# A fused LoRA and mixture layer: two transposes moved from TensorE to VectorE blocks, layer 2 in one piece

## The chip, the core and the metric

The kernel runs on one core of a Trainium2 chip. Its time is the device time of one execution in microseconds (us). The engines are named as in the profile: PE is TensorE (PEld its weight loads), DVE is VectorE, ACT is ScalarE, POOL is GpSimd, SP is SyncE, which here issues every DMA. Work is ordered between engines by semaphores alone.

## The reference, cut to what matters

1024 tokens x (8 batches of 128) with 512 features pass through two layers. Everything is fp32.

```python
# layer 1: base product plus rank-16 adapters of the best 2 of 8 experts
logits = x @ Wr.T + 5.0 * one_hot(itok)
gates = two best logits, softmax over the two, 0 elsewhere        # [n, 8]
y = x @ W.T + 2.0 * einsum(x @ A[e].T, gates, B[e])
# layer 2: all experts, weights cut at a learned threshold
p = softmax(y @ W_gate.T)
w = relu(p - sigmoid(y @ W_thr.T + b_thr) / 8);  w = w / sum(w)
out = x + y @ W_base.T + b_base + 2.0 * einsum(y @ A2[e].T, w, B2[e])
```

## The kernel before

The kernel never forms y. It multiplies the weights first: F = M1T beside (W times M2T, plus the identity for the residual), where M1T holds layer 1's narrow columns (128 adapter columns "ER", 8 gate logits) and M2T layer 2's narrow columns (N2 = 138: adapters, gates, threshold) and its 512 wide ones. Then x times F gives per token both layers' narrow values (`x_narrow`, 274 columns, copied by ACT into `xn`) and the wide output part (`out_x`, 512 columns). What layer 1's adapters add is hg (the adapter values times gates) times G, where G = B1 times M2T: `y2` = xn's second part + hg times G_narrow, and in the output hg times G. Layer 2's adapters add hw times B2T.

For fp32 accuracy each large product is three passes over operands split in a high part (cast to fp32r) and a low part (the rest): hi x hi, hi x lo, lo x hi. `three` lists them and `product` issues them. The high part is cast by ACT, the low part is made on DVE by `minus`.

The tokens form T = 8 tiles of 128; a group is GROUP = 4 tiles. hg and hw are computed with tokens on partitions, but as left operand of a product they are needed with their 128 adapter columns on partitions, so they are transposed:

- hg: `layer1_gates(g)` on DVE, 21 small steps that wait for each other by `link`, then PE transposes four tiles against an identity matrix into a PSUM bank (`transpose_hg`, line 422), ACT copies that bank to `hgT` and casts it to `hgT_hi`, DVE makes `hgT_lo`.
- y2 of a group: eight fp32 matmuls (line 452; each tile counts as two), DVE adds xn (`y2_sum`), `layer2_shift`, ACT's exponential, `layer2_gates`, hw, and the same transpose for hw (`transpose_hw`).
- An output tile is complete after `out_x` (12 matmuls) and `out_lora` (3 with hgT, 3 with hwT). DVE adds the bias (`out_sum`), and SP stores the tile. The last tile is handled in two halves of 256 columns in two banks.

The order on each engine is written out by hand. PE's has out_x tiles between the steps of layer 1 and 2 of the two groups, so that it has work while DVE and ACT run the gate chains. PSUM's eight banks: four to seven, then zero and one, are a ring of six for the output; two and three hold G and then the transposes; zero and one hold xn and y2 before they join the ring.

Of the kernel before, what the change touches and what calls it, by code (L numbers as in the profile page):

```python
# [25 lines left out]
ALU = mybir.AluOpType  # L26
# [7 lines left out]
P = 128  # L34
# [9 lines left out]
def adaln_ffn_kernel(nc, xT, itok, W, M1T, M2T, B1, B2T, b_base, b_thr, out):  # L44
    CHUNKS, _, K, CT = xT.shape
    _, Q, D = W.shape
    O = out.shape[1]
# [8 lines left out]
    PAIR = 2  # L56
# [14 lines left out]
    with ctx:  # L71
# [3 lines left out]
        def sem(name):  # L75
# [14 lines left out]
        ident = sb("ident", [P, P])  # L90
# [42 lines left out]

        out_sb = xT_sb[:, :, :].rearrange("p k n -> p (k n)").rearrange("p (t o) -> p t o", o=O)
# [22 lines left out]
        f_mm, xn_mm, g_mm, y2_mm, out_mm, hg_T, hw_T = map(sem, (  # L157
            "f_mm", "xn_mm", "g_mm", "y2_mm", "out_mm", "hg_T", "hw_T"))

        m2_hi, m1_hi, x_hi, f_hi, xn_sc, gn_sc, g_hi, hg_sc, hg_hi, hw_hi, exp1, exp2 = map(sem, (  # L160
            "m2_hi", "m1_hi", "x_hi", "f_hi", "xn_sc", "gn_sc", "g_hi", "hg_sc", "hg_hi", "hw_hi", "exp1", "exp2"))
# [3 lines left out]
        gap_set, hg_set, y2_set, shift_set, hw_set, out_set, step_done = map(sem, (  # L165
            "gap_set", "hg_set", "y2_set", "shift_set", "hw_set", "out_set", "step_done"))

        ident_zero, ident_set, shifted_zero, shifted_set, iota_set, rank_set, b1_hi, b1_lo, b2_hi, b2_lo = map(sem, (
            "ident_zero", "ident_set", "shifted_zero", "shifted_set", "iota_set", "rank_set", "b1_hi", "b1_lo", "b2_hi", "b2_lo"))
# [50 lines left out]
        def _(pool):  # L220
# [25 lines left out]
        def _(act):  # L246
# [49 lines left out]
            def exp_shifted(g):  # L296

                act.wait_ge(shift_set, 2 * (g + 1))
                nc.scalar.activation(ex[:, g * GROUP:(g + 1) * GROUP, :], shifted[:, g * GROUP:(g + 1) * GROUP, :],
                                     ACT.Exp).then_inc(exp2, 1)  # L300

            def hwT_copy(g):

                act.wait_ge(hw_T, g + 1)
                copy(hwT_hi[:, group_tok(g)], bank[TR_BANK[g]][:, :]).then_inc(hw_hi, 1)
# [25 lines left out]
        def _(pe):  # L331
# [88 lines left out]
            def transpose_group(h, g):  # L420
                for i in range(GROUP):
                    last = nc.tensor.transpose(bank[TR_BANK[g]][:, i * P:(i + 1) * P], h[:, g * GROUP + i, :], ident[:, :])  # L422
                return last

            def transpose_hg(g):

                pe.wait_ge(hg_set, g + 1)
                if g == 0:
                    pe.wait_ge(ident_set, 1)

                pe.wait_ge(g_lo, g + 1)
                transpose_group(hg, g).then_inc(hg_T, 1)

            def transpose_hw(g):

                pe.wait_ge(hw_set, g + 1)

                pe.wait_ge(hg_lo, g + 1)
                transpose_group(hw, g).then_inc(hw_T, 1)

            def y2_group(g):

                pe.wait_ge(gn_sc, 1)
                pe.wait_ge(hg_sc, g + 1)
                for j in range(g * GROUP // PAIR, (g + 1) * GROUP // PAIR):

                    if j < 2:
                        pe.wait_ge(xn_sc, T - 1 + j)
                    else:
                        pe.wait_ge(y2_set, j - 1)  # L450
                    for i in range(PAIR):
                        last = nc.tensor.matmul(bank[Y2_BANK[j % 2]][:, i * N2:(i + 1) * N2],  # L452
                                                hgT[:, tok(PAIR * j + i)], G_narrow[:, :], start=True, stop=True)
                    last.then_inc(y2_mm, 1)

            def out_x(t):

                if t < K:  # L460
                    pe.wait_ge(f_lo, 2 * K)
                elif t < RING:
                    pe.wait_ge(y2_set, T // PAIR - RING + 1 + t)
                else:
                    pe.wait_ge(out_set, t - RING + 1)
                if t < T - 1:
                    parts = [(bank[OUT_BANK[t % RING]][:, :], slice(NX, NF))]
                else:

                    pe.wait_ge(hw_lo, 1)  # L470
                    parts = [(bank[HALF_BANK[h]][:, 0:HALF], slice(NX + h * HALF, NX + (h + 1) * HALF)) for h in range(2)]
                for dst, cols in parts:
                    terms = []
                    for k in range(K):
                        terms += three(xT_hi[:, k, tok(t)], xT_lo[:, k, tok(t)], F_hi[:, k, cols], F_lo[:, k, cols])
                    product(dst, terms, last=False)

            def lora(dst, t, cols):

                product(dst,  # L480
                        three(hgT_hi[:, tok(t)], hgT_lo[:, tok(t)], G_hi[:, cols], G_lo[:, cols])
                        + three(hwT_hi[:, tok(t)], hwT_lo[:, tok(t)], B2T_hi[:, cols], B2T_lo[:, cols]),
                        first=False).then_inc(out_mm, 1)

            def out_lora(t):
                if t == 0:
                    pe.wait_ge(b2_lo, 1)

                pe.wait_ge(hw_lo, t // GROUP + 1)
                if t < T - 1:  # L490
                    lora(bank[OUT_BANK[t % RING]][:, :], t, slice(0, O))
                else:
                    for h in range(2):
                        lora(bank[HALF_BANK[h]][:, 0:HALF], t, slice(h * HALF, (h + 1) * HALF))

            for t in range(GROUP):
                x_narrow(t)

            pe.wait_ge(b1_lo, 1)
            for (a, b), n in zip(PART, G_BANK):
# [260 lines left out]
```

## Time and profile before

| | |
|---|---|
| time, median of 3 runs | 76.69 us (76.56 to 76.85) |
| time of the profiled execution | 76.21 us |
| its span, first to last instruction | 74.4 us |
| PE busy | 71.0 us, 95% |
| DVE busy | 42.6 us, 57% |
| ACT busy | 19.7 us, 27% |
| POOL busy | 6.1 us, 8% |
| granted TensorE clock | 1.00 |
| DMA, mean over the span | 104 GB/s |

The span is counted from the first to the last instruction of the core; the 1.8 us by which the execution's time exceeds it lie around it. Busy times of PE overlap: a matmul's record is longer than the distance to the next one's start, so distances between starts are the better price of an instruction there. The rows on which the argument rests are shown further below, numbered in groups.

### The profile page before, as it was taken

To read this page: it belongs to the slowest core of one execution; us is meant where nothing else is said; L and a number is where in the kernel's file an instruction comes from. 1 tells how busy PE (TensorE), PEld (TensorE's weight loads), DVE (VectorE), ACT (ScalarE), POOL (GpSimd) and SP (SyncE) were. 2 spreads that over 40 slices of the span, in tenths; PEclk is the share of its full clock that TensorE was granted. 3 is DMA by queue.
4 is the path that set the end of the run, shared out by engine and by line. 5 is a ranking of instruction groups with operands and counts; after the bars stand their busy time and mean duration, and the time that the engine had idled before them with its cause. 6 is when DMAs were issued, how large, how long until landed. Compare 5 with 4: busy or idle time off the path is not lost.

```text
span 74.4 us, 1154 instructions
## 1 busy us (share of the span) xinstructions
PE 71.0 (95%) x428; PEld 64.1 (86%) x428; DVE 42.6 (57%) x122; ACT 19.7 (27%) x43; POOL 6.1 (8%) x13
## 2 busy tenths in 40 slices
PE   5999999999999999999999999999999999999950
PEld 5599999999999999999898889888888888998840
DVE  2182799967834988930889559828816120303560
ACT  6220666619359304233510330030030000000000
POOL 2400000002993000000000000000000000000000
PEclk9999999999999999999999999999999999999999
DMA  0899999999000000000000000000030321030364
GB/s 7 247 296 320 348 370 379 349 337 313 24 0 0 0 0 0 4 9 0 0 0 0 0 0 0 0 0 9 0 137 4 141 84 57 0 141 0 141 259 164
DMA packets 6100, 7.70 MB, mean 104 GB/s; under 512 B 720, under 2 KB 4048, under 8 KB 6096
## 3 DMA queue, kind: packets, MB, share of 16 engines
q1 hardware_dynamic: 6096, 7.65, 31.0%
q8 instruction: 3, 0.05, 0.3%
q14 instruction: 1, 0.01, 0.0%
HBM read 5.55 MB, written 2.10 MB: 103 GB/s over the span
## 4 chain that ended last, share of the span: by engine, by line
PE 95%; DVE 1%; issue 0%
PE bank L335 66%; PE bank L350 20%; PE bank L357 3%; PE bank L452 3%; PE bank L422 2%; PE bank L345 2%; DVE xT_sb L711 1%
## 5 line engine op out<-in xcount | busy, mean ns | idle before, releaser
L335 PE MATMUL bank<-F_hi,xT_hi 128*128 128x274 f32 (+2 forms) x68 | 23.1, 339 | 0.0
L335 PE MATMUL bank<-F_lo,xT_hi 128*128 128x274 f32 (+2 forms) x68 | 22.5, 332 | 0.0
L335 PE MATMUL bank<-F_hi,xT_lo 128*128 128x274 f32 (+2 forms) x68 | 22.5, 332 | 0.0
L335 PEld LDWEIGHTS bank<-F_hi,xT_lo 128*128 128x128 f32 x68 | 12.8, 189 | 1.2
L335 PEld LDWEIGHTS bank<-F_lo,xT_hi 128*128 128x128 f32 x68 | 12.9, 189 | 1.0
L335 PEld LDWEIGHTS bank<-F_hi,xT_hi 128*128 128x128 f32 x68 | 12.8, 189 | 1.0
L685 DVE TENSOR_TENSOR xT_sb<-bank,b_sb 128x512 f32<-128x512 f32 x7 | 4.8, 690 | 10.9 <-PE bank L335 10.9
L350 PE MATMUL bank<-M2T_hi,W_lo 128*128 128x240 f32 (+1 forms) x32 | 9.2, 311 | 0.0
L350 PE MATMUL bank<-M2T_lo,W_hi 128*128 128x240 f32 (+1 forms) x32 | 8.6, 314 | 0.0
L541 DVE TENSOR_TENSOR xT_lo<-xT_sb,xT_hi 128x1024 fp32r<-128x1024 f32 x4 | 5.9, 1470 | 3.1 <-ACT xT_hi L251 3.0
L350 PE MATMUL bank<-M2T_hi,W_hi 128*128 128x240 f32 (+1 forms) x32 | 6.8, 331 | 0.0
L350 PEld LDWEIGHTS bank<-M2T_lo,W_hi 128*128 128x128 f32 x32 | 6.0, 195 | 0.0
L350 PEld LDWEIGHTS bank<-M2T_hi,W_lo 128*128 128x128 f32 x32 | 5.9, 189 | 0.0
L350 PEld LDWEIGHTS bank<-M2T_hi,W_hi 128*128 128x128 f32 x32 | 5.2, 197 | 0.4 <-issue 0.2
L541 DVE TENSOR_TENSOR M2T_lo<-M2T_sb,M2T_hi 128x240 fp32r<-128x240 f32 (+1 forms) x8 | 3.9, 493 | 1.9 <-ACT M2T_hi L251 1.9
L251 ACT CAST M2T_hi<-M2T_sb 128x240 fp32r<-128x240 f32 (+1 forms) x8 | 3.4, 463 | 5.7 <-DMA M2T_sb<-in_M2T_dram 5.7
L251 ACT COPY xn<-bank 128x274 f32<-128x274 f32 x8 | 3.1, 391 | 6.6 <-PE bank L335 6.6
L251 ACT CAST xT_hi<-xT_sb 128x1024 fp32r<-128x1024 f32 x4 | 4.2, 1061 | 1.3 <-DMA xT_sb<-in_xT_dram 1.3
L251 ACT CAST hwT_hi<-bank 128x512 fp32r<-128x512 f32 x2 | 1.2, 586 | 11.0 <-PE bank L422 11.0
L541 DVE TENSOR_TENSOR F_lo<-bank,F_hi 128x240 fp32r<-128x240 f32 (+1 forms) x8 | 3.4, 488 | 0.8 <-ACT F_hi L251 0.8
L251 ACT CAST F_hi<-bank 128x240 fp32r<-128x240 f32 (+1 forms) x8 | 3.2, 447 | 1.7 <-PE bank L350 1.7
L335 PE MATMUL bank<-G_lo,hgT_hi 128*128 128x512 f32 (+1 forms) x9 | 3.3, 368 | 0.0
(94 smaller groups left out, 92.6 us busy)
## 6 DMA issues: line engine op xcount, KB each, us to landing
xT_sb<-in_xT_dram SPq DMA_DIRECT2D x4, 512.0 KB, 7.6
out_dram<-xT_sb SPq DMA_DIRECT2D x7, 256.0 KB, 2.0
M2T_sb<-in_M2T_dram SPq DMA_DIRECT2D x3, 325.0 KB, 4.9
W_sb<-in_W_dram SPq DMA_DIRECT2D x3, 256.0 KB, 4.5
M1T_sb<-in_M1T_dram SPq DMA_DIRECT2D x1, 272.0 KB, 6.4
W_sb<-in_W_dram SPq DMA_DIRECT2D x2, 128.0 KB, 2.2
B_sb<-in_B_dram SPq DMA_DIRECT2D x1, 256.0 KB, 8.9
B2T_sb<-in_B2T_dram SPq DMA_DIRECT2D x1, 256.0 KB, 6.7
```

Source lines behind the costliest of these rows:

```text
L251: return nc.scalar.copy(dst, src)
L335: mm = nc.tensor.matmul(dst, lhsT, rhs, start=first and n == 0, stop=last and n == len(terms) - 1)
L345: nc.tensor.matmul(bank[0][:, 0:P], ones, ones, start=True, stop=True)
L350: return nc.tensor.matmul(bank[F_BANK[i][k]][:, 0:b - a], W_part[:, q, k * P:(k + 1) * P], M2T_part[:, q, a:b], start=False, stop=last)
L357: return nc.tensor.matmul(bank[F_BANK[i][k]][:, 0:b - a], shifted_ident[:, WIDE:WIDE + P], shifted_ident[:, from_col:from_col + b - a], st ...
L422: last = nc.tensor.transpose(bank[TR_BANK[g]][:, i * P:(i + 1) * P], h[:, g * GROUP + i, :], ident[:, :])
L452: last = nc.tensor.matmul(bank[Y2_BANK[j % 2]][:, i * N2:(i + 1) * N2], hgT[:, tok(PAIR * j + i)], G_narrow[:, :], start=True, stop=True)
L541: return nc.vector.tensor_tensor(lo, whole, hi.bitcast(F32), ALU.subtract)
L685: nc.vector.tensor_tensor(out_sb[:, t, :], bank[OUT_BANK[t % RING]][:, :], b_sb[:, :], ALU.add).then_inc(out_set, 1)
L711: nc.vector.tensor_tensor(out_sb[:, T - 1, half], bank[HALF_BANK[h]][:, 0:HALF], b_sb[:, half], ALU.add).then_inc(out_set, 1)
```

## The change

hg and hw no longer go through PE and PSUM. DVE transposes them in SBUF in blocks of 32 partitions by 32 columns. One instruction takes one block of each of the four tiles of a group (32 partitions x 128 elements), reads it from partition quarter i and writes it to quarter j. 16 such instructions make a group, 64 the whole. ACT casts the high parts from SBUF. The identity matrix for the transposes is gone.

Layer 2 runs once for all eight tiles rather than once for each group: y2 is three, three and two tiles in banks 0, 1 and 2, added in three steps, followed by one shift, one exponential and one set of gates of double width. Only the product hw, its transposes, cast and subtraction stay in groups of four.

With the transposes' two banks free, eight banks hold the output: every tile but the last half has a bank of its own. PE first computes out_x for four tiles, then y2, then out_x for tiles 4 to 6 and the first half of tile 7; then the parts with hg (`lora_g`) and those with hw (`lora_b`) separately. The second half of tile 7 (`out_x_half(1)`) reuses tile 0's bank after out_sum(0). On DVE the low parts of F's second piece, x_low(3) and "spoken" are ordered anew.

```diff
-    PAIR = 2
+    TRIPLE = 3
+    SQ = 32
...
+        hwT = W_sb[:, :, :].rearrange("p q d -> p (q d)")[:, 0:T * P]
+        hgT_tiles = hgT[:, :].rearrange("p (t n) -> p t n", n=P)
+        hwT_tiles = hwT.rearrange("p (t n) -> p t n", n=P)
...
-        TR_BANK = [2, 3]
-        Y2_BANK = [0, 1]
-        OUT_BANK = [4, 5, 6, 7, 0, 1]
-        RING = len(OUT_BANK)
+        Y2_BANK = [0, 1, 2]
+        OUT_BANK = [4, 5, 6, 7, 3, 0, 1]
         HALF = O // 2
-        HALF_BANK = [OUT_BANK[(T - 1) % RING], TR_BANK[0]]
+        HALF_BANK = [2, OUT_BANK[0]]
+        TRIPLES = [(t, min(t + TRIPLE, T)) for t in range(0, T, TRIPLE)]
...
-            nc.gpsimd.memset(ident[:, :], 0.0).then_inc(ident_zero, 1)
-            pool.wait_ge(ident_zero, 1)
-            nc.gpsimd.affine_select(out=ident[:, :], in_=ident[:, :], compare_op=ALU.not_equal, fill=1.0,
-                                    base=0, pattern=[[-1, P]], channel_multiplier=1).then_inc(ident_set, 1)
...
-            def hgT_copy(g):
-
-                act.wait_ge(hg_T, g + 1)
-                copy(hgT[:, group_tok(g)], bank[TR_BANK[g]][:, :]).then_inc(hg_sc, 1)
-                copy(hgT_hi[:, group_tok(g)], bank[TR_BANK[g]][:, :]).then_inc(hg_hi, 1)
+            def hgT_high(g):
+
+                act.wait_ge(hgT_set, BLOCKS * (g + 1))
+                copy(hgT_hi[:, group_tok(g)], hgT[:, group_tok(g)]).then_inc(hg_hi, 1)
...
+            def exp_shifted():
+
+                act.wait_ge(shift_set, 2)
+                nc.scalar.activation(ex[:, :, :], shifted[:, :, :], ACT.Exp).then_inc(exp2, 1)
+
+            def hwT_high(g):
+
+                act.wait_ge(hwT_set, BLOCKS * (g + 1))
+                copy(hwT_hi[:, group_tok(g)], hwT[:, group_tok(g)]).then_inc(hw_hi, 1)
...
-            hgT_copy(0)
+            hgT_high(0)
             exp_gap(1)
-            hgT_copy(1)
-            exp_shifted(0)
-            hwT_copy(0)
-            exp_shifted(1)
-            hwT_copy(1)
+            hgT_high(1)
+            exp_shifted()
+            for g in range(2):
+                hwT_high(g)
...
+            def y2_all():
 
                 pe.wait_ge(gn_sc, 1)
-                pe.wait_ge(hg_sc, g + 1)
-                for j in range(g * GROUP // PAIR, (g + 1) * GROUP // PAIR):
-
-                    if j < 2:
-                        pe.wait_ge(xn_sc, T - 1 + j)
+                pe.wait_ge(hgT_set, BLOCKS * T // GROUP)
+                for n, (a, b) in zip(Y2_BANK, TRIPLES):
+                    if n < 2:
+                        pe.wait_ge(xn_sc, T - 1 + n)
                     else:
-                        pe.wait_ge(y2_set, j - 1)
-                    for i in range(PAIR):
-                        last = nc.tensor.matmul(bank[Y2_BANK[j % 2]][:, i * N2:(i + 1) * N2],
-                                                hgT[:, tok(PAIR * j + i)], G_narrow[:, :], start=True, stop=True)
+                        pe.wait_ge(g_lo, 1)
+                    for t in range(a, b):
+                        last = nc.tensor.matmul(bank[n][:, (t - a) * N2:(t - a + 1) * N2], hgT[:, tok(t)],
+                                                G_narrow[:, :], start=True, stop=True)
                     last.then_inc(y2_mm, 1)
+            def x_part(dst, t, cols):
+                terms = []
+                for k in range(K):
+                    terms += three(xT_hi[:, k, tok(t)], xT_lo[:, k, tok(t)], F_hi[:, k, cols], F_lo[:, k, cols])
+                product(dst, terms, last=False)
...
+                if t == 0:
                     pe.wait_ge(f_lo, 2 * K)
-                elif t < RING:
-                    pe.wait_ge(y2_set, T // PAIR - RING + 1 + t)
+                elif OUT_BANK[t] == G_BANK[1]:
+                    pe.wait_ge(g_lo, 2)
+                elif OUT_BANK[t] in Y2_BANK:
+                    pe.wait_ge(y2_set, Y2_BANK.index(OUT_BANK[t]) + 1)
+                x_part(bank[OUT_BANK[t]][:, :], t, slice(NX, NF))
+
+            def out_x_half(h):
+
+                if h == 0:
+                    pe.wait_ge(y2_set, len(TRIPLES))
                 else:
...
+                    pe.wait_ge(out_set, 1)
+                x_part(bank[HALF_BANK[h]][:, 0:HALF], T - 1, slice(NX + h * HALF, NX + (h + 1) * HALF))
+
+            def lora_g(dst, t, cols):
+
+                pe.wait_ge(g_lo, 2)
+                pe.wait_ge(hg_lo, t // GROUP + 1)
+                product(dst, three(hgT_hi[:, tok(t)], hgT_lo[:, tok(t)], G_hi[:, cols], G_lo[:, cols]),
+                        first=False, last=False)
+
+            def lora_b(dst, t, cols):
+
+                pe.wait_ge(b2_lo, 1)
+                pe.wait_ge(hw_lo, t // GROUP + 1)
+                product(dst, three(hwT_hi[:, tok(t)], hwT_lo[:, tok(t)], B2T_hi[:, cols], B2T_lo[:, cols]),
                         first=False).then_inc(out_mm, 1)
...
-            transpose_hg(0)
-            out_x(0)
-            y2_group(0)
-            out_x(1)
-            transpose_hg(1)
-            out_x(2)
-            y2_group(1)
-            out_x(3)
-            transpose_hw(0)
-            out_x(4)
-            out_lora(0)
-            out_lora(1)
-            transpose_hw(1)
-            for t in range(5, T):
+            for t in range(GROUP):
                 out_x(t)
-                out_lora(t - 3)
-            for t in range(T - 3, T):
-                out_lora(t)
+            y2_all()
+            for t in range(GROUP, T - 1):
+                out_x(t)
+            out_x_half(0)
+            for t in range(GROUP):
+                lora_g(*whole(t))
+            for t in range(GROUP):
+                lora_b(*whole(t))
+            for t in range(GROUP, T - 1):
+                lora_g(*whole(t))
+            out_x_half(1)
+            for t in range(GROUP, T - 1):
+                lora_b(*whole(t))
+            for h in range(2):
+                lora_g(*half_of_last(h))
+                lora_b(*half_of_last(h))
...
-            f_low(0)
-
-            for c in range(2, CHUNKS):
-                x_low(c)
-            f_low(1)
-
+            for k in range(K):
+                f_low(0, k)
+
+            x_low(2)
             dve.wait_ge(ld_itok, 16)
             dve.wait_ge(iota_set, 1)
             link(nc.vector.tensor_tensor(spoken[:, :, :], over_experts(itok_sb[:, :]), expert[:, :, :], ALU.is_equal))
+            for k in range(K):
+                if k == 2:
+                    x_low(3)
+                f_low(1, k)
+
+            def transpose_group(dst_tiles, src, g, done):
+
+                tiles = slice(g * GROUP, (g + 1) * GROUP)
+                for i in range(0, P, SQ):
+                    for j in range(0, P, SQ):
+                        nc.vector.transpose(dst_tiles[j:j + SQ, tiles, i:i + SQ],
+                                            src[i:i + SQ, tiles, j:j + SQ]).then_inc(done, 1)
...
+                link(nc.vector.tensor_tensor(hg[:, s, :].rearrange("p t (e r) -> p t e r", e=E),
+                                             xn[:, s, 0:ER].rearrange("p t (e r) -> p t e r", e=E),
+                                             over_rank(g1[:, s, :]), ALU.mult))
+                transpose_group(hgT_tiles, hg, g, hgT_set)
...
+            def y2_sum(n):
+
+                a, b = TRIPLES[n]
+                dve.wait_ge(y2_mm, n + 1)
+                nc.vector.tensor_tensor(y2[:, a:b, :],
+                                        bank[Y2_BANK[n]][:, 0:(b - a) * N2].rearrange("p (i c) -> p i c", i=b - a),
+                                        xn[:, a:b, N1:NX], ALU.add).then_inc(y2_set, 1)
...
+            def layer2_shift():
+
+                s = slice(0, T)
+                dve.wait_ge(ld_bthr, 16)
+                dve.wait_ge(y2_set, len(TRIPLES))
...
+            def layer2_gates():
+
+                s = slice(0, T)
+                dve.wait_ge(exp2, 1)
...
+            def hw_group(g):
+
+                s = slice(g * GROUP, (g + 1) * GROUP)
+                link(nc.vector.tensor_tensor(hw[:, s, :].rearrange("p t (e r) -> p t e r", e=E),
+                                             y2[:, s, 0:ER].rearrange("p t (e r) -> p t e r", e=E),
+                                             over_rank(g2[:, s, :]), ALU.mult))
+                transpose_group(hwT_tiles, hw, g, hwT_set)
...
             layer1_gates(1)
             hgT_low(0)
-            y2_sum(0)
-            layer2_shift(0)
-            layer2_gates(0)
+            for n in range(len(TRIPLES)):
+                y2_sum(n)
+            layer2_shift()
             hgT_low(1)
-            y2_sum(1)
-            layer2_shift(1)
+            layer2_gates()
+            hw_group(0)
             hwT_low(0)
-            layer2_gates(1)
+            hw_group(1)
             dve.wait_ge(ld_b, 16)
             out_sum(0)
             hwT_low(1)
```

## Rows read from the trace of the kernel before

**Rows 1.** Head of the page: busy time and share; granted clock in 40 slices
```profile
span 74.4 us, 1154 instructions
...
PE 71.0 (95%) x428; PEld 64.1 (86%) x428; DVE 42.6 (57%) x122; ACT 19.7 (27%) x43; POOL 6.1 (8%) x13
...
PEclk9999999999999999999999999999999999999999
```

**Rows 2.** Chain that ended last, in order: start, us, what
```profile
34.78 0.43 PE bank L422 x4
35.21 2.78 PE bank L335 x12
...
49.09 5.52 PE bank L335 x24
```

**Rows 3.** Timeline, PE: start us, duration us, instruction
```profile
34.61 0.60 PE L422 MATMUL bank<-ident,hg 128*128 128x128 f32 x4
...
37.83 1.10 PE L452 MATMUL bank<-G_narrow,hgT 128*128 128x138 f32 x8
38.68 0.48 PE L335 MATMUL bank<-F_hi,xT_hi 128*128 128x512 f32 x1
...
63.20 0.28 PE L335 MATMUL bank<-F_hi,xT_hi 128*128 128x256 f32 x1
...
66.06 0.39 PE L335 MATMUL bank<-G_hi,hgT_hi 128*128 128x512 f32 x1
...
71.50 0.28 PE L335 MATMUL bank<-B2T_hi,hwT_lo 128*128 128x256 f32 x1
```

**Rows 4.** Timeline, DVE, low parts and first gate chain
```profile
23.40 1.23 DVE L541 TENSOR_TENSOR xT_lo<-xT_sb,xT_hi 128x1024 fp32r<-128x1024 f32 x1 [2.27 <-ACT xT_hi L251]
24.55 2.05 DVE L541 TENSOR_TENSOR F_lo<-bank,F_hi 128x410 fp32r<-128x410 f32 x4
...
26.77 0.19 DVE L600 SCALAR_TENSOR_TENSOR logit<-spoken,xn 128x32 f32<-128x32 f32 x1
26.99 0.19 DVE L602 TENSOR_REDUCE top<-logit 128x4 f32<-128x32 f32 x1
...
30.83 0.69 DVE L625 TENSOR_TENSOR hg<-xn,g 128x512 f32<-128x512 f32 x1
31.44 0.75 DVE L541 TENSOR_TENSOR G_lo<-bank,G_hi 128x102 fp32r<-128x102 f32 x2
35.23 0.19 DVE L600 SCALAR_TENSOR_TENSOR logit<-spoken,xn 128x32 f32<-128x32 f32 x1 [3.05 <-ACT xn L251]
```

**Rows 5.** Timeline, ACT: fourth xn copy, first hwT cast
```profile
25.09 0.39 ACT L251 COPY xn<-bank 128x274 f32<-128x274 f32 x1 [0.63 <-PE bank L335]
...
49.13 0.59 ACT L251 CAST hwT_hi<-bank 128x512 fp32r<-128x512 f32 x1 [5.73 <-PE bank L422]
```

**Rows 6.** Timeline, DVE, y2 and first layer-2 gates
```profile
39.90 0.68 DVE L541 TENSOR_TENSOR hgT_lo<-bank,hgT_hi 128x512 fp32r<-128x512 f32 x1
40.50 0.79 DVE L642 TENSOR_TENSOR y<-bank,xn 128x276 f32<-128x276 f32 x2
41.39 0.19 DVE L652 TENSOR_REDUCE top<-y 128x4 f32<-128x32 f32 x1
...
41.95 0.18 DVE L657 TENSOR_TENSOR shifted<-y,top 128x32 f32<-128x32 f32 x1
43.43 0.17 DVE L664 TENSOR_SCALAR den<-ex 128x4 f32<-128x4 f32 x1 [1.29 <-ACT ex L299]
...
45.48 0.69 DVE L678 TENSOR_TENSOR hw<-y,g 128x512 f32<-128x512 f32 x1
```

**Rows 7.** Groups of instructions, DVE: count, busy us, mean ns
```profile
L565 DVE CAST W_hi<-W_sb 128x512 fp32r<-128x512 f32 x3 | 1.3, 423 | 0.0
```

**Rows 8.** Window 72 to 73 us: busy by engine, clock, DMA share, GB/s
```profile
72.00:73.00 1.00, 0.00 (x0) 0.00 (x0) 0.24 (x1) 0.00 (x0) 0.00 (x0) 1.00 1.00 361
```

**Rows 9.** Timeline, SyncE's queue: the stores of the output
```profile
54.25 15.99 SPq L208 DMA_DIRECT2D out_dram<-xT_sb  x6
```

More of the change, by code:

```diff
@@ L155, in adaln_ffn_kernel @@
         stored = sem("stored")
[L157 to L161, printed above, removed]
+        f_mm, xn_mm, g_mm, y2_mm, out_mm = map(sem, ("f_mm", "xn_mm", "g_mm", "y2_mm", "out_mm"))
+        m2_hi, m1_hi, x_hi, f_hi, xn_sc, gn_sc, g_hi, hg_hi, hw_hi, exp1, exp2 = map(sem, (
+            "m2_hi", "m1_hi", "x_hi", "f_hi", "xn_sc", "gn_sc", "g_hi", "hg_hi", "hw_hi", "exp1", "exp2"))
         w_hi, w_lo, m2_lo, m1_lo, x_lo, f_lo, g_lo, hg_lo, hw_lo = map(sem, (
             "w_hi", "w_lo", "m2_lo", "m1_lo", "x_lo", "f_lo", "g_lo", "hg_lo", "hw_lo"))
[L165 to L169, printed above, removed]
+        gap_set, hgT_set, y2_set, shift_set, hwT_set, out_set, step_done = map(sem, (
+            "gap_set", "hgT_set", "y2_set", "shift_set", "hwT_set", "out_set", "step_done"))
+        shifted_zero, shifted_set, iota_set, rank_set, b1_hi, b1_lo, b2_hi, b2_lo = map(sem, (
+            "shifted_zero", "shifted_set", "iota_set", "rank_set", "b1_hi", "b1_lo", "b2_hi", "b2_lo"))
+        BLOCKS = (P // SQ) ** 2
         def tok(t):
@@ L418, in x_narrow @@
                 last.then_inc(xn_mm, 1)
[L420 to L432, printed above, removed]
@@ L466, in out_x @@
[L466 to L476, printed above, removed]
@@ L478, in lora @@
[L478 to L482, printed above, removed]
-                        first=False).then_inc(out_mm, 1)
[L485 to L494, printed above, removed]
+                elif OUT_BANK[t] == G_BANK[1]:
+                    pe.wait_ge(g_lo, 2)
+                elif OUT_BANK[t] in Y2_BANK:
+                    pe.wait_ge(y2_set, Y2_BANK.index(OUT_BANK[t]) + 1)
@@ new lines, in lora_b, with whole, half_of_last @@
+            def lora_b(dst, t, cols):
+                pe.wait_ge(b2_lo, 1)
+                pe.wait_ge(hw_lo, t // GROUP + 1)
+                product(dst, three(hwT_hi[:, tok(t)], hwT_lo[:, tok(t)], B2T_hi[:, cols], B2T_lo[:, cols]),
+                        first=False).then_inc(out_mm, 1)
+            def whole(t):
+                return bank[OUT_BANK[t]][:, :], t, slice(0, O)
+            def half_of_last(h):
+                return bank[HALF_BANK[h]][:, 0:HALF], T - 1, slice(h * HALF, (h + 1) * HALF)
@@ L573, in x_low, with f_low @@
                 minus(xT_lo[:, :, chunk_tok(c)], xT_sb[:, :, chunk_tok(c)], xT_hi[:, :, chunk_tok(c)]).then_inc(x_lo, 1)
-            def f_low(i):
+            def f_low(i, k):
                 a, b = PART[i]
-                for k in range(K):
-                    dve.wait_ge(f_hi, i * K + k + 1)
-                    minus(F_lo[:, k, N1 + a:N1 + b], bank[F_BANK[i][k]][:, 0:b - a],
-                          F_hi[:, k, N1 + a:N1 + b]).then_inc(f_lo, 1)
+                dve.wait_ge(f_hi, i * K + k + 1)
+                minus(F_lo[:, k, N1 + a:N1 + b], bank[F_BANK[i][k]][:, 0:b - a],
+                      F_hi[:, k, N1 + a:N1 + b]).then_inc(f_lo, 1)
             x_low(0)
@@ L629, in hgT_low @@
+                transpose_group(hgT_tiles, hg, g, hgT_set)
             def hgT_low(g):
                 dve.wait_ge(hg_hi, g + 1)
-                minus(hgT_lo[:, group_tok(g)], bank[TR_BANK[g]][:, :], hgT_hi[:, group_tok(g)]).then_inc(hg_lo, 1)
+                minus(hgT_lo[:, group_tok(g)], hgT[:, group_tok(g)], hgT_hi[:, group_tok(g)]).then_inc(hg_lo, 1)
             def hwT_low(g):
                 dve.wait_ge(hw_hi, g + 1)
-                minus(hwT_lo[:, group_tok(g)], bank[TR_BANK[g]][:, :], hwT_hi[:, group_tok(g)]).then_inc(hw_lo, 1)
@@ L637, in y2_sum @@
-            def y2_sum(g):
-                for j in range(g * GROUP // PAIR, (g + 1) * GROUP // PAIR):
-                    pair = slice(PAIR * j, PAIR * (j + 1))
-                    dve.wait_ge(y2_mm, j + 1)
-                    nc.vector.tensor_tensor(y2[:, pair, :],
-                                            bank[Y2_BANK[j % 2]][:, 0:PAIR * N2].rearrange("p (i c) -> p i c", i=PAIR),
-                                            xn[:, pair, N1:NX], ALU.add).then_inc(y2_set, 1)
-            def layer2_shift(g):
-                s = slice(g * GROUP, (g + 1) * GROUP)
-                if g == 0:
-                    dve.wait_ge(ld_bthr, 16)
-                dve.wait_ge(y2_set, (g + 1) * GROUP // PAIR)
+                minus(hwT_lo[:, group_tok(g)], hwT[:, group_tok(g)], hwT_hi[:, group_tok(g)]).then_inc(hw_lo, 1)
```

26 lines of the change are left out of this document (1 added, 25 removed).

## The prediction, made before the change was run

> **What bounds the kernel now.** I read the head of the page first: it gives TensorE (PE) 95% of the span [rows 1]. The chain of waits, read next, ends in the same place. From the first matmul to the end it runs on PE and nowhere stops for another engine, through transposes, the fp32 matmuls of y2 and the main products, and only the last sum and store follow it [rows 2]. So every PE microsecond removed is a microsecond gained, as long as no other engine becomes late. Then I read PE's timeline for the prices, and VectorE's (DVE) and ScalarE's (ACT) around the two gate chains to see how late each can become [rows 3 to 6]. The last views are for the stores at the end [rows 8, 9].
>
> **What goes from PE.** Four groups of four transposes stand in the chain at 0.43 or 0.44 us each [rows 2]: together 1.75. The 0.60 busy in the timeline is mostly overlap [rows 3], so the chain's figure counts. The eight y2 matmuls of one group take 38.68 - 37.83 = 0.85 us plus about 0.09 for the slower change back [rows 3]. All sixteen at once take 1.70 + 0.09 = 1.79, against 1.88 in two groups: 0.09 less. All other products stay, only in another order. The gain on PE would be 1.84 us if it never waited. Laid out: PE leaves the narrow products at 34.61, four output tiles at 2.78 [rows 2] bring it to 45.73, where y2 must begin. From there: y2 1.79, three tiles 8.34, a half tile 1.43 (24 half-width matmuls take 66.06 - 63.20 = 2.86 [rows 3]), four lora_g 2.73, four lora_b 2.73, three lora_g 2.05: 19.08 until out_x_half(1). After it 1.43 + 2.05 + 1.44 = 4.92. The end is 69.73 instead of 71.50 + 0.12 = 71.62 [rows 3]: 1.89, the same as 1.84 within the rounding of the pieces. (Two loras, twelve matmuls, are 5.52 - 2.78 = 2.74 [rows 2].)
>
> **What comes onto DVE.** 64 block transposes, 16 in each of four groups, each of 32 partitions by 128 elements. Everything hangs on t, the time from the start of one to the start of the next. The trace has no such instruction, so I bound it. Duration: 512 elements take 0.69, 32 elements 0.19 [rows 4], which is 1.04 ns an element and about 0.157 fixed; a one-input cast fits that too (0.423 for 512 at twice the rate) [rows 7]. For 128 that is 0.290. If a block has to be collected before its first row can leave, add 32 elements: 0.323. Spacing: two independent instructions start closer than one lasts (40.50 - 39.90 = 0.60 for one of 0.68, so 0.08 closer [rows 6]); two linked by a semaphore start farther apart (26.99 - 26.77 = 0.22 for 0.19, so 0.03 farther [rows 4]). Hence t lies between 0.21 and 0.36. No two neighbours in the trace write to different partitions, and here each block goes to another quarter than the one before. I take it that this costs the overlap: nearer to the linked row, with a middle duration of 0.305 and a gap of 0.01, **t = 0.315**.
>
> The Trainium skill ("VectorE: DVE Perf Modes", section "Two Vector instructions with no wait between them") states that an instruction whose output starts in another quadrant than the last is held until all earlier ones have finished. No row before tests it. By that rule t cannot be under the duration, and the gain is less than the full 1.84 us; without it the whole gain comes. The same page's section "The three transpose paths" lists 311 ns for a transpose of 128 columns, an estimate for this one, which with the rule would give t of 0.31 or a little more.
>
> **DVE's first chain.** The reordering helps. Two of the four later F_lo pieces and "spoken" move ahead of x_low(3), into the 2.27 us in which DVE sat idle before 23.40 [rows 4]. Behind it stay two pieces, at 2.05 / 4, about 0.49 apart. The logit step starts at 24.55 + 0.98 = 25.53 instead of 26.77; the fourth xn is in at 25.09 + 0.39 = 25.48 [rows 5], so it does not hold it. From logit to the product hg are 30.83 - 26.77 = 4.06 [rows 4], then 0.69 + 0.04: transposes begin at 30.32. After 16 t come both G_lo (0.67 till the next may start), layer1_gates(1) again 4.06 + 0.73, and 16 t more: hgT complete at 35.78 + 32 t. (The second gates once waited for xn until 35.23 [rows 4]; with t over 0.27 they no longer do.) PE's y2 starts some 0.19 later, a hop and a weight load. It waits if t is over 0.305; at 0.315 it waits **0.3 us**. On ACT, hgT_high(0) now waits for the transposes with exp_gap(1) queued behind it, but that is wanted only 1.8 us into the second gates. The removed hgT copies were on no path, nor was POOL's identity.
>
> **DVE's second chain**, counted from y2's first matmul Y. The last y2_sum ends at Y + 2.41 (16 matmuls, then 0.43 for two tiles). Then the shift (0.56 + 0.04 to the last of its operations, for eight tiles instead of four [rows 6]) and hgT_low(1) in the shadow of which the exponential runs: gates from Y + 3.78. They took 45.48 - 43.43 = 2.05 [rows 6]; six of them have 32 elements more, 0.2. Product hw of four tiles 0.73: transposes from Y + 6.77. After 16 t, DVE waits for ACT's cast (0.59 [rows 5], 0.67 with hops; behind that wait stands hw_group(1)), subtracts, 0.60, makes the second product, 0.73, and transposes again: free at Y + 8.77 + 32 t. Only now can it run out_sum(0), 0.69, although that bank has long been complete, and out_x_half(1) waits for just this bank: with 0.2 for the hop and load it can start at Y + 9.66 + 32 t. PE is there at Y + 19.08. So it waits if t is over 0.295; at 0.315, **0.66 us**. hw_lo(1) is not late: ready at Y + 8.25 + 16 t = Y + 13.3, wanted at Y + 14.3.
>
> **Sum.** With both waits PE's end is 45.73 + (32 t - 9.77) + 9.66 + 32 t + 4.92, so 50.54 + 64 t: 70.70 at 0.315, 0.92 before 71.62. **Stores:** the first store leaves not at 54.25 [rows 9] but after 65, so eight tiles are stored in the last 6 us. The engines moved 361 GB/s when full [rows 8], 0.73 us for a tile's 262 KB, and DVE delivers a tile every 0.60 to 0.69. By that the last piece meets a backlog of some 0.2 (bounds 0 and 0.6). Net gain 0.7 us of the profiled 76.21 (span 74.4 plus 1.8 around it). The median of the runs shown, 76.69, is 0.48 higher and I subtract from it: **76.0 us**.
>
> **Rivals.** (a) Blocks overlap like other independent instructions, t from 0.20 to 0.24. For it: every unlinked pair in the trace does. No wait on PE, all of 1.84: 74.8. (b) *Slower*: each block starts only a semaphore's distance after the end of a full-length one, t from 0.33 to 0.36. The place is the two waits on PE above, the price 64 ns for each ns of t. Even at t = 0.326 nothing is gained; at 0.345 the end is 72.62, with 0.2 for stores 1.2 us later than before: 77.9, and at 0.36 78.9. For it: 0.22 for 0.19 in every link of the gate chains. Against it: no semaphore is awaited between blocks. (c) An fp32 block goes at half rate, t of 0.42 or more, or is split into its tiles: over 82 us. Against it: DVE's fp32 operations here all go at one element a cycle or better.
>
> **How the numbers follow.** Forecast, t from 0.29 to 0.33: chance 0.45, own range 74.8 to 76.9. (a) 0.20, (b) 0.30, (c) 0.05. A measurement of this kernel tells about 0.5% from no change, 0.38 us. With the stores' 0.2, that means t under 0.320 is faster and over 0.332 slower. Of the forecast's 0.45 I put 0.29 under 0.320 and 0.14 in between, so faster is 0.49, same 0.14, slower 0.37. The range goes from just under (a), 74.6, to t = 0.35, 78.3, which leaves out (c) and the upper part of (b).
>
> **What would show it.** In the profile of the changed kernel: no transposes on PE; 64 short transposes on DVE whose spacing is t directly; logit near 25.5; a wait of PE on DVE before y2, near 45.7, and one before out_x_half(1), near 65; the first store after 65. If t is under 0.29 both waits are missing. The forecast goes wrong by t above all. Beyond that: a granted clock under 1.0 after these waits (before it is full throughout, with PE never idle [rows 1]), a longer backlog of stores, or a duration of ACT's cast from SBUF unlike the one from a bank.

## The result, and the profile after

The changed kernel took 78.82 us (median of 4 runs, 78.71 to 79.27), the kernel before 76.77 in the same session: a ratio of 1.026, 95% interval 1.022 to 1.030, so slower. Run again later (e1 below) it was 78.65 against 77.10, 1.019 (1.013 to 1.025). The forecast was 76.0, a gain.

The page of the profiled execution (78.71 us), head, granted clock, chain by engine, and the two groups of block transposes:

```profile
span 76.7 us, 1176 instructions
...
PE 70.6 (92%) x412; PEld 63.2 (82%) x412; DVE 60.2 (78%) x171; ACT 19.0 (25%) x40; POOL 5.6 (7%) x11
...
PEclk9999999999999999999999999999999999999999
...
PE 69%; DVE 22%; issue 3%; ACT 1%; DVEq 0%
...
L577 DVE STREAM_TRANSPOSE W_sb<-hw 32x128 f32<-32x128 f32 x32 | 9.7, 303 | 1.0
L577 DVE STREAM_TRANSPOSE hgT<-hg 32x128 f32<-32x128 f32 x32 | 9.7, 303 | 1.0
```

PE has less to do than before [rows 1], 70.6 instead of 71.0, in a span 2.3 us longer, and the chain is no longer all PE: 22% of it is VectorE. The 64 blocks are 32 + 32 instructions of 303 ns.

VectorE's timeline, from the first gates to the last sums:

```profile
26.34 0.18 DVE L584 SCALAR_TENSOR_TENSOR logit<-spoken,xn 128x32 f32<-128x32 f32 x1
...
30.39 0.69 DVE L609 TENSOR_TENSOR hg<-xn,g 128x512 f32<-128x512 f32 x1
31.11 5.32 DVE L577 STREAM_TRANSPOSE hgT<-hg 32x128 f32<-32x128 f32 x16
36.46 0.75 DVE L516 TENSOR_TENSOR G_lo<-bank,G_hi 128x102 fp32r<-128x102 f32 x2
...
41.90 5.31 DVE L577 STREAM_TRANSPOSE hgT<-hg 32x128 f32<-32x128 f32 x16
...
48.30 1.65 DVE L626 TENSOR_TENSOR y<-bank,xn 128x414 f32<-128x414 f32 x3 [0.36 <-PE bank L425]
...
54.42 5.32 DVE L577 STREAM_TRANSPOSE W_sb<-hw 32x128 f32<-32x128 f32 x16
60.42 0.69 DVE L516 TENSOR_TENSOR hwT_lo<-W_sb,hwT_hi 128x512 fp32r<-128x512 f32 x1 [0.69 <-ACT hwT_hi L249]
...
61.75 5.32 DVE L577 STREAM_TRANSPOSE W_sb<-hw 32x128 f32<-32x128 f32 x16
67.10 0.69 DVE L673 TENSOR_TENSOR xT_sb<-bank,b_sb 128x512 f32<-128x512 f32 x1
67.75 0.69 DVE L516 TENSOR_TENSOR hwT_lo<-W_sb,hwT_hi 128x512 fp32r<-128x512 f32 x1
68.36 4.00 DVE L673 TENSOR_TENSOR xT_sb<-bank,b_sb 128x512 f32<-128x512 f32 x6
```

Sixteen blocks take 5.32 us from the first start to the last end, so t = (5.32 - 0.30) / 15 = **0.334**, from one start to the next: each starts 0.03 after the one before has ended. The first gates answer to [rows 4], y2 and the second gates to [rows 6]. From the second set of transposes of hg, at 41.90, to the last whole tile VectorE idles for 0.36 and 0.69 us only: it is now the chain.

PE's timeline at its two waits and at its end, and the same waits from the view of who waited for whom (us in total, times, longest):

```profile
46.33 0.40 PE L330 MATMUL bank<-F_hi,xT_lo 128*128 128x512 f32 x1
47.31 2.12 PE L425 MATMUL bank<-G_narrow,hgT 128*128 128x138 f32 x16 [0.59 <-issue]
...
66.37 0.39 PE L330 MATMUL bank<-G_hi,hgT_lo 128*128 128x512 f32 x1
67.84 0.38 PE L330 MATMUL bank<-F_hi,xT_hi 128*128 128x256 f32 x1 [1.08 <-DVE xT_sb L673]
...
72.78 0.28 PE L330 MATMUL bank<-B2T_hi,hwT_lo 128*128 128x256 f32 x1
```

```profile
PE bank L330 <- DVE xT_sb L673: 1.1, 1, 1.1
...
PE bank L425 <- issue: 0.6, 1, 0.6
```

The first wait is the one before y2. It is put down as "issue", but hgT is complete at 41.90 + 5.31 = 47.21 and y2 starts at 47.31. The matmul before it started at 46.33 and the next could have followed at 46.56, so 0.75 is lost. In the same way the second costs 67.84 - 66.60 = 1.24, ending 0.05 after out_sum(0), which ran from 67.10 to 67.79. Behind each wait PE needs a little more: the second matmul starts 0.19 after the first instead of 0.12 in y2, and 0.22 instead of 0.12 in out_x_half(1), together 0.2.

The queue of SyncE, whose first row answers to [rows 9] (six stores from a loop, one and two written out), and two of its single rows:

```profile
67.99 5.12 SPq L211 DMA_DIRECT2D out_dram<-xT_sb  x6
73.32 0.36 SPq L213 DMA_DIRECT2D out_dram<-xT_sb  x1
73.73 0.94 SPq L217 DMA_DIRECT2D out_dram<-xT_sb  x2
```

```profile
71.01 0.34 SPq L211 DMA_DIRECT2D out_dram<-xT_sb  x1
```

```profile
71.89 0.34 SPq L211 DMA_DIRECT2D out_dram<-xT_sb  x1
```

The loop issues a store every 0.88 us, while the tiles come every 0.66 on average (six sums in 4.00 us). So the last half tile, summed at 73.52, is issued at about 74.2, 0.7 late, and the span ends 3.2 us after the last sum. Before, it ended 2.2 after.

**A part that is not the change.** The first matmuls of 240 columns run slowly until about 6.2: a pair of them (x2) every 0.43 us. In the profiled execution of before it was a pair every 0.22 already from 4.81 on, after the same work on PE. PE's timeline, after and then before:

```profile
4.94 0.63 PE L345 MATMUL bank<-M2T_hi,W_lo 128*128 128x240 f32 x2
5.37 0.63 PE L345 MATMUL bank<-M2T_hi,W_hi 128*128 128x240 f32 x2
5.79 0.63 PE L345 MATMUL bank<-M2T_lo,W_hi 128*128 128x240 f32 x2
```

```profile
4.81 0.39 PE L350 MATMUL bank<-M2T_hi,W_lo 128*128 128x240 f32 x2
5.03 0.39 PE L350 MATMUL bank<-M2T_hi,W_hi 128*128 128x240 f32 x2
```

This put the first narrow product at 19.57 instead of 18.78. The granted clock is 1.00 in both records. In the thirteen other traces of this study it came between 19.24 and 20.12, the kernel before with its stores written out among them (19.24). The slow pairs are one reason. They belong to neither kernel: e10, with the instructions of before, still has one at 5.36, and e3, with those of the changed kernel, is as fast at 4.83 as before was. The other reason is the loads. In e3 PE then waits 1.1 us for ScalarE's cast of M2T's third piece, for whose load ScalarE waited until 8.74 (in before until 7.40); e4 waits 1.2 in the same way for the second piece. Timeline of e10, timeline of e3, and who waited for whom in e3:

```profile
5.36 0.60 PE L350 MATMUL bank<-M2T_hi,W_hi 128*128 128x240 f32 x2
```

```profile
4.83 0.39 PE L345 MATMUL bank<-M2T_hi,W_lo 128*128 128x240 f32 x2
```

```profile
PE bank L345 <- ACT M2T_hi L249: 1.1, 1, 1.1
```

The execution of before that I had was an early one, as its 76.21 us against a median of 76.69 said. I therefore measure PE's progress from each kernel's own first narrow product:

| kernel | first narrow product | last sum ends, from there | from there to the end of the span | median us | ratio to before |
|---|---|---|---|---|---|
| before | 18.78 | 53.45 | 2.2 | | |
| changed | 19.57 | 53.95 | 3.2 | 78.82 | 1.026 |
| e1 changed again | 19.66 | 53.91 | 3.2 | 78.65 | 1.019 |
| e2 same quarter | 19.46 | 51.75 | 2.4 | 75.56 | 0.981 |
| e3 other loop outside | 20.12 | 53.93 | 3.2 | 79.08 | 1.023 |
| e4 sum between | 20.07 | 53.94 | 3.9 | 79.36 | 1.028 |
| e5 few stores | 19.66 | 53.92 | 2.6 | 78.13 | 1.016 |
| e6 all on PE | 19.71 | 53.56 | 2.4 | 77.43 | 1.009 |
| e7 hg on PE | 19.64 | 52.62 | 2.4 | 76.36 | 0.994 |
| e8 second hg on PE | 19.75 | 52.20 | 2.4 | 75.94 | 0.987 |
| e9 changed, stores written out | 19.52 | 54.33 | 2.2 | 77.87 | 1.009 |
| e10 before, stores written out | 19.24 | 53.46 | 2.2 | 77.17 | 1.001 |
| e11 e8, stores written out | 19.29 | 52.20 | 2.2 | 75.63 | 0.983 |
| e12 e11, half tile earlier | 19.57 | 52.17 | 2.2 | 75.50 | 0.977 |

Freed from that offset, the change costs 0.5 us up to the last sum and 1.0 us in the stores behind it, 1.5 in all. That is what e1 measured (78.65 - 77.10 = 1.55). The first session measured 2.05; the 0.5 between them is not explained. The two traces of the kernel before have the two earliest first narrow products, so the traces alone do not exclude that a part of the offset belongs to the kernel. The times speak against it: over the thirteen other rows the medians moved against before by 0.1 us more on average than the last sum and the tail together (from 0.2 less to 0.6 more), not by 0.8.

### The profile page after: what moved, and what is told of

It reads as the page before. It is cut to its first block, busy times and chain, and to the rows that moved or that the text cites. A ratio compares the mean times of both kernels' runs of the same rounds, so it can differ in the third digit from the quotient of the medians.

```text
span 76.7 us, 1176 instructions
## 1 busy us (share of the span) xinstructions
PE 70.6 (92%) x412; PEld 63.2 (82%) x412; DVE 60.2 (78%) x171; ACT 19.0 (25%) x40; POOL 5.6 (7%) x11
## 4 chain that ended last, share of the span: by engine, by line
PE 69%; DVE 22%; issue 3%; ACT 1%; DVEq 0%
PE bank L330 42%; PE bank L345 20%; DVE W_sb L577 12%; PE bank L352 3%; PE bank L425 2%; DVE hw L665 2%; PE bank L340 2%; DVE y L626 1%; DVE xT_sb L673 1%; DVE hwT_lo L516 1%; ACT hwT_hi L249 1%; DVE hgT_lo L516 1%; DVE xT_sb L699 1%; DVE rden L650 0%; DVE negated L636 0%
## 5 line engine op out<-in xcount | busy, mean ns | idle before, releaser
L577 DVE STREAM_TRANSPOSE W_sb<-hw 32x128 f32<-32x128 f32 x32 | 9.7, 303 | 1.0
L577 DVE STREAM_TRANSPOSE hgT<-hg 32x128 f32<-32x128 f32 x32 | 9.7, 303 | 1.0
L345 PE MATMUL bank<-M2T_lo,W_hi 128*128 128x240 f32 (+1 forms) x32 | 9.1, 329 | 0.0
L345 PEld LDWEIGHTS bank<-M2T_hi,W_lo 128*128 128x128 f32 x32 | 6.4, 206 | 0.0
L249 ACT CAST hwT_hi<-W_sb 128x512 fp32r<-128x512 f32 x2 | 1.2, 618 | 15.3 <-DVE W_sb L577 15.3
```

Of the source, the lines that this page charges most:

```text
L249: return nc.scalar.copy(dst, src)
L345: return nc.tensor.matmul(bank[F_BANK[i][k]][:, 0:b - a], W_part[:, q, k * P:(k + 1) * P], M2T_part[:, q, a:b], start=False, stop=last)
L577: nc.vector.transpose(dst_tiles[j:j + SQ, tiles, i:i + SQ], src[i:i + SQ, tiles, j:j + SQ]).then_inc(done, 1)
```

## The experiments

**e1, the changed kernel once more.**

> The changed kernel once more, unchanged, to see whether the 0.8 us by which its weight products started to run fast later (matmuls of 410 columns 0.43 us apart until 6.2 us instead of until 4.8) belong to the kernel or to that execution. If to the kernel: the narrow products (first matmul of line 330) start again at 19.6 us. If to the execution: anywhere from 18.8 to 19.6, and t, the spacing of the transposes, is again 0.333 and both waits of TensorE are there. Time 78.8 either way.

Measured: 78.65 us (1.013 to 1.025), first narrow product at 19.66, sixteen blocks again 5.32. The expectation calls the slow matmuls 410 columns wide; the rows show pairs of 240. Neither reading of the early phase was settled by this run alone. The rows of e3 and e10 above settle it for the slow pairs. What decides how long they last, and when the loads land, stays open.

**e2, blocks that do not change quarter.**

```diff
-                        nc.vector.transpose(dst_tiles[j:j + SQ, tiles, i:i + SQ],
-                                            src[i:i + SQ, tiles, j:j + SQ]).then_inc(done, 1)
+                        nc.vector.transpose(place_in[g][0:SQ, place[0] * GROUP:(place[0] + 1) * GROUP, :],
+                                            src[0:SQ, tiles, j:j + SQ]).then_inc(done, 1)
```

> All 64 blocks are read from partitions 0 to 31 and written to partitions 0 to 31 of a scratch area; hgT and hwT are not filled by them, so the adapters' part of the output is left out in effect. Same count, same shape. If it is the change of quarter that takes the overlap away: spacing falls to 0.303 - 0.08 = 0.22, both waits of TensorE (0.78 and 1.24 us) vanish, the store backlog too, about 75.8. Rival, the transposes themselves never overlap whatever their quarters: spacing stays 0.333 and the time 78.8.

Measured: 75.56 us, ratio 0.981 (0.975 to 0.987). VectorE's timeline at the first two groups, the first block by itself, and a row in the list of groups:

```profile
30.98 3.19 DVE L585 STREAM_TRANSPOSE blocks_sb<-hg 32x128 f32<-32x128 f32 x16
...
40.69 3.20 DVE L585 STREAM_TRANSPOSE M2T_sb<-hg 32x128 f32<-32x128 f32 x16
```

```profile
30.98 0.30 DVE L585 STREAM_TRANSPOSE blocks_sb<-hg 32x128 f32<-32x128 f32 x1
```

```profile
L585 DVE STREAM_TRANSPOSE blocks_sb<-hg 32x128 f32<-32x128 f32 x16 | 3.2, 260 | 0.0
```

Sixteen blocks take 3.19: t = (3.19 - 0.26) / 15 = 0.195, and every block but the first is also recorded shorter, 0.257. Both waits of PE are gone. The last sum comes 51.75 after the first narrow product, 1.70 earlier than before: nearly all of what PE could gain. So the transposes overlap like other independent instructions, and what prevents it in the changed kernel is the change of quarter. The edit changes one thing more: a block is written as one run of 128 elements, not as four pieces of 32. That does not make a block shorter by itself, as the first one of each group, which has none in front of it to overlap with, lasts 0.30 as in the changed kernel. A run with the quarters kept and the four pieces as well was not made.

**e3, the loops over the blocks swapped.**

```diff
-                for i in range(0, P, SQ):
-                    for j in range(0, P, SQ):
+                for j in range(0, P, SQ):
+                    for i in range(0, P, SQ):
```

> The two loops over blocks are swapped: now 12 of 16 neighbours keep the output quarter and change the input quarter. If a change of either quarter takes the overlap away: spacing stays 0.333, time 78.8. If only a change of the output quarter does: spacing 0.22 inside a run of four, 0.25 on average, both waits gone, about 75.9.

Measured: 79.08 us, 1.023 (1.016 to 1.030). VectorE's timeline, the first group of hg:

```profile
31.65 5.31 DVE L577 STREAM_TRANSPOSE hgT<-hg 32x128 f32<-32x128 f32 x16
```

The same 5.31 as in the changed kernel, within 0.01. Here the output stays in its quarter for four blocks and the input moves, and nothing overlaps: a new quarter on either side is enough. That is the rule of the Trainium skill ("VectorE: DVE Perf Modes", section "Two Vector instructions with no wait between them"), by which an instruction is held if its input or its output starts in another quadrant than the last one's. e2 and e3 agree with it on both sides, and t adds its size: 0.334 held against 0.195 not held, for 32 partitions by 128 elements.

**e4, the sum that PE waits for put in front.**

```diff
+                    if between and i in between:
+                        between[i]()
...
-            hw_group(1)
             dve.wait_ge(ld_b, 16)
-            out_sum(0)
+            hw_group(1, {SQ: lambda: out_sum(0)})
```

> out_sum(0) is put among the blocks of the last group, after its second row of four, instead of after all sixteen. The wait of TensorE before out_x_half(1), 1.24 us, vanishes. If that wait is only where the VectorE chain shows, the total stays: hwT_low(1) still comes after all blocks and one sum, lora_b(4) then waits for it instead, 78.8 within 0.3. Rival, the order of that one sum costs the 1.24 us: 77.6.

Measured: 79.36 us, 1.028 (1.022 to 1.035). VectorE's timeline at the last group, and PE's wait:

```profile
62.25 2.64 DVE L577 STREAM_TRANSPOSE W_sb<-hw 32x128 f32<-32x128 f32 x8
64.92 0.69 DVE L675 TENSOR_TENSOR xT_sb<-bank,b_sb 128x512 f32<-128x512 f32 x1
65.64 2.65 DVE L577 STREAM_TRANSPOSE W_sb<-hw 32x128 f32<-32x128 f32 x8
68.97 0.69 DVE L516 TENSOR_TENSOR hwT_lo<-W_sb,hwT_hi 128x512 fp32r<-128x512 f32 x1 [0.69 <-ACT hwT_hi L249]
69.58 3.67 DVE L675 TENSOR_TENSOR xT_sb<-bank,b_sb 128x512 f32<-128x512 f32 x6
```

```profile
PE bank L330 <- DVE hwT_lo L516: 1.1, 1, 1.1
```

The wait only moved. PE now stops 1.1 us before lora_b(4) for hwT_low(1), and the last sum ends at the same 53.94 from the first narrow product. It is 0.7 slower than e1 nonetheless, where I expected the same. out_sum(0) had filled the 0.69 in which VectorE waits for ScalarE's cast; now that time is idle, and six sums follow from 69.58 in one run, which the loop of stores cannot follow: 3.9 us from the last sum to the end instead of 3.2.

**e5, three stores fewer.**

```diff
-            with sp.Fori(0, T - 2) as t:
+            with sp.Fori(3, T - 2) as t:
```

> Tiles 0 to 2 of the output are not stored; nothing else differs. If the stores back up behind each other: TensorE ends at the same time, and the distance from the last sum's end to the end of the span falls from 3.2 us to the 2.2 of the kernel before, time 77.8. Rival, no backlog and the tail is a fixed price: 78.8.

Measured: 78.13 us, 1.016 (1.010 to 1.022); last sum at the same place, the tail 2.6 instead of 3.2. The stores do back up, but three fewer take away only 0.6 of the excess of 1.0. The three that the loop still issues start 0.9 apart again.

**e6, everything of the change but the blocks.** All four transposes are PE's again, into banks 2 and 3, with ScalarE's copies from there; y2 after three tiles, hw's transposes around lora_g(0 to 3), and out_x_half(0) only after lora_b(3), as its bank serves them first. The edit is shown in part.

```diff
+            transpose_hg(0)
+            out_x(0)
+            out_x(1)
+            transpose_hg(1)
+            out_x(2)
+            y2_all()
...
+            transpose_hw(0)
             for t in range(GROUP):
                 lora_g(*whole(t))
+            transpose_hw(1)
```

> Only the rest of the change: layer 2 in one piece, separate lora_g and lora_b, the new order, but all four transposes back on TensorE with ScalarE's copies from the bank. If the loss is all in VectorE's blocks: TensorE never waits, saves only the 0.09 us of the second y2 group, and the time is that of before within 0.4 (76.3 to 77.1). Rival, the one-piece layer 2 with its longer way to the first hw is late by itself: a wait before lora_b(0) or the stores' backlog shows, over 77.5.

Measured: 77.43 us, 1.009 (1.004 to 1.013), outside what I gave by 0.3. PE waits for nobody after the first 10 us; its last sum is 0.1 later than before, not 0.1 earlier, and the tail is 2.4 against 2.2. PE's timeline at y2:

```profile
44.77 2.04 PE L448 MATMUL bank<-G_narrow,hgT 128*128 128x138 f32 x16
46.56 0.48 PE L340 MATMUL bank<-F_hi,xT_hi 128*128 128x512 f32 x1
```

Sixteen y2 matmuls in one piece take 46.56 - 44.77 = 1.79 and not twice 0.85, plus the slower change back of 0.09: 1.88, the same as in two groups. So that half of the 0.2 on PE was never to be had; the other 0.1 stays open. The rest of the change is thus no gain by itself: it costs 0.3 us by the traces and 0.6 to 0.7 by the times, part of the whole change's loss.

**e7, hg on PE, hw in blocks.** As e6, but hw's parts stay those of the changed kernel.

> hg is transposed on TensorE as before, hw in blocks on VectorE. 32 blocks fewer, 10.7 us at 0.333, in the first chain, so y2 can start after three output tiles, and both waits should be gone: TensorE would be busy 0.88 us less than before (two transpose groups) plus 0.09: 75.8, and the stores leave early. Rival, the hw chain alone still makes TensorE wait before out_x_half(1): 76.5 or more.

Measured: 76.36 us, 0.994 (0.990 to 0.997). Both waits are gone, and the last sum is 0.83 earlier than before, where 0.97 was expected, 0.09 of it from y2. The tail takes 0.2 back, and the gain is 0.6% where 1.5% was expected.

**e8, only the second hg group on PE.**

```diff
+            out_x(0)
+            out_x(1)
+            x_part(bank[OUT_BANK[2]][:, :], 2, slice(NX, NF), range(K // 2))
+            transpose_hg1()
+            x_part(bank[OUT_BANK[2]][:, :], 2, slice(NX, NF), range(K // 2, K))
+            y2_all()
```

> Only the second hg group is transposed on TensorE, between the halves of out_x(2); the first hg group and hw go through blocks on VectorE. The first group's blocks (5.3 us) fill the 3 us in which VectorE waited for xn and delay the second gates by about 1.1. If that leaves slack: 0.44 us less TensorE than with hg on TensorE, 75.4. Rival, the second hg is then late for its place in out_x(2), a wait of TensorE of up to 1 us in its place: 76.3.

Measured: 75.94 us, 0.987 (0.982 to 0.993). VectorE's timeline:

```profile
31.28 5.31 DVE L605 STREAM_TRANSPOSE hgT<-hg 32x128 f32<-32x128 f32 x16
36.62 0.76 DVE L544 TENSOR_TENSOR G_lo<-bank,G_hi 128x102 fp32r<-128x102 f32 x2
...
44.30 0.69 DVE L544 TENSOR_TENSOR hgT_lo<-bank,hgT_hi 128x512 fp32r<-128x512 f32 x1 [1.67 <-ACT hgT_hi L258]
...
51.24 5.32 DVE L605 STREAM_TRANSPOSE W_sb<-hw 32x128 f32<-32x128 f32 x16
...
58.57 5.31 DVE L605 STREAM_TRANSPOSE W_sb<-hw 32x128 f32<-32x128 f32 x16
63.91 0.69 DVE L704 TENSOR_TENSOR xT_sb<-bank,b_sb 128x512 f32<-128x512 f32 x1
```

48 blocks run at the held price, and none of it shows: y2's inputs are there in time, and VectorE reaches out_sum(0) at 63.91, not 67.10. The last sum is 1.25 earlier than before; three groups of transposes less and y2 in one piece were to give 1.4. The expected 75.4 was missed by this and by the tail, 2.4 against 2.2.

**e9 and e10, the stores written out**, in the changed kernel and in the kernel before.

```diff
-            with sp.Fori(0, T - 2) as t:
+            for t in range(T - 2):
                 sp.wait_ge(out_set, t + 1)
-                sp.dma_start(out_tiles[bass.ds(t, 1)], out_sb[:, bass.ds(t, 1), :]).then_inc(stored, 16)
+                sp.dma_start(out_tiles[t], out_sb[:, t, :]).then_inc(stored, 16)
```

> The changed kernel with the loop of SyncE over the first six stores written out with fixed addresses. In the changed kernel the loop issued a store every 0.88 us, while VectorE had a tile ready every 0.65. If the loop is what backs up: the stores follow the sums at 0.6 to 0.7, the last one is issued within 0.1 us of its sum (it was 0.7 late) and the tail shrinks from 3.2 us to 2.3: 77.8. Rival, the DMA engines are what is full: the tail stays over 3, 78.6.

> The same edit alone in the kernel before, as a control. Its last tiles are 1.37 us apart, more than the loop's 0.88, so nothing waits for the loop: 76.95, no change within 0.5%. If the written-out stores change anything else (instruction fetch, a lighter issue), the time moves.

Measured: 77.87 us, 1.009 (1.006 to 1.012), in the changed kernel; 77.17, 1.001 (0.999 to 1.004), in the one before. SyncE's queue in e9:

```profile
68.16 4.21 SPq L211 DMA_DIRECT2D out_dram<-xT_sb  x6
72.72 0.33 SPq L213 DMA_DIRECT2D out_dram<-xT_sb  x1
73.17 1.05 SPq L217 DMA_DIRECT2D out_dram<-xT_sb  x2
```

Six stores in 4.21 instead of 5.12, each 0.03 after the end of its sum. The tail is 2.2 us, though in this execution PE's wait before y2 was 0.4 longer. The edit is worth 0.8 us where tiles are ready every 0.66 us, and nothing that can be measured where they come every 1.37: the loop, not the transfer, was the limit. Writing it out takes away both the loop's branch and the computed addresses; which of them takes the time was not separated.

**e11 and e12, the better kernel.** e8 with the stores written out, and in e12 with out_x_half(1) between lora_b(5) and lora_b(6).

> The kernel with only the second hg group on TensorE, and the stores written out. There the tail is 2.45 us against 2.17 before, so up to 0.3 us is to be had: 75.7. Without an effect of the loop: 75.95.

> As the one before, and out_x_half(1) stands between lora_b(5) and lora_b(6), so that tiles 4 and 5 are complete 1.4 us earlier. TensorE's work is the same. If the stores still queue behind each other at the end: 0.1 to 0.2 us faster than without it, 75.5. If the written-out loop has already removed the queue: no difference.

Measured: 75.63 us, 0.983 (0.979 to 0.987), and 75.50, 0.977 (0.973 to 0.981). The tail is 2.2 in both. Both are faster than the kernel before, by about 2%, and so than the changed one; the 0.13 us between them is less than their intervals can tell.

## Why the prediction was wrong, point by point

- **What PE saves**: right but for y2. The four groups of transposes, 1.75 us, are there to be saved: e2, without the waits, showed 1.70. The 0.09 for y2 in one piece is not: the prediction doubled the 0.85 of eight matmuls, which holds one short last distance, 0.03 where the others are 0.12; sixteen take 1.79 (e6).
- **Blocks wait for each other**: right as a mechanism. I sided with the wait (t = 0.315) against the overlap, and e2 and e3 show that the quarter decides it.
- **The size of t**: the first term that failed. Not 0.315 but 0.334, the lower part of rival (b). The duration, 0.303, was within 2 ns of the middle that I took, and 8 ns under the 311 ns that the prediction names as an estimate. The gap was 0.03, not 0.01: the distance of two linked instructions [rows 4], which I had halved and more for want of a semaphore; no row gave a reason for that. Each of the 64 blocks carries it to PE's end, so 0.019 x 64 = **1.2 us**.
- **The two waits**: right in place, and near in size once t is put right. With 0.334 the formulas give 0.92 and 1.27; measured 0.75 and 1.24. That the second fits so well is partly luck: from y2 to the first block of hw VectorE took 54.42 - 47.31 = 7.11 instead of 6.77, and PE came to its wait at 66.60 - 47.31 = 19.29 instead of 19.08, two errors that partly cancel. That e4 only moved this wait shows that it is the end of VectorE's chain and not the sum's place.
- **The first chain**: logit was to start at 25.53; it started at 26.34, which is 25.55 when the later start is taken off.
- **The stores**: the second term that failed, 1.0 us instead of 0.2. I priced the transfers by the rate of the DMA engines, but the loop's 0.88 us a store came first. In the trace of before it did not show: its tiles were never closer than 1.37.
- **Sum**: the forecast's 0.92 earlier for PE becomes 0.3 later with the right t. Measured is 0.5 later, and the rows account for it: the waits, 1.99, and 0.2 for the slower matmuls behind them, less the 1.70 of e2. The 1.0 of stores comes on top: 1.5 us slower instead of 0.7 faster. Against a gain of 0.7 each of the two failed terms, 1.2 too little for t and 0.8 too little for the stores, would have been enough alone.
- **Rival (b)** had sign and mechanism; its chance of 0.30 was too low for a price where 1 ns counts 64 times and the nearest linked rows all said 0.03. That its 77.9, for t = 0.345, lies near to the measured time is luck: at 0.334 its own sum gives 76.69 + 0.3 + 0.2 = 77.2, and the stores make up most of the rest.
- **The base**: the profiled execution of before was 0.5 us early. It moved no difference in the forecast, as I had subtracted from the median, but it makes the two traces look 0.8 us further apart than the kernels are.

## What to carry to other kernels

Before moving work to an engine with slack, multiply the uncertainty of one instruction's price by the number of instructions in series: here 19 ns came to 1.2 us, more than the whole forecast gain, and moving three groups of four instead of all four (e8) won 1.0 us where moving all of them lost 1.5. Where an engine becomes the chain, a wait taken from one place turns up at the next thing that this engine delivers (e4). When results bunch at the end, look at how fast the queue can issue its stores, not only at how fast they move.

## What the runs showed of the hardware that was not expected

- A block transpose of 32 partitions by 128 fp32 elements lasts 0.257 us and starts 0.195 after the one before if neither quarter changes; 0.303 and 0.334 if one does (e2, changed kernel, e3).
- A loop of SyncE with register addresses issues a store every 0.88 us, though the issuing instruction itself is recorded with 0.34 (changed kernel, the same in e2 to e4 and e6 to e8 wherever tiles were ready sooner); written out, stores follow tiles 0.60 to 0.73 apart without falling behind (e9).
- The first matmuls can run at half their later rate for about 1.4 us longer in one execution than in another (a pair of 240 columns 0.43 us apart until 6.2, not 4.8), at a recorded clock of 1.00. It belongs to neither kernel (e3, e10), and one trace beside one other shows it as a difference between them. Where the matmuls are fast early, PE can wait for a late load instead, 1.1 us in e3.
